# Sums by node of two successive edge blocks made in one visit to TensorE's column tiles, in two PSUM banks

## The chip, the core and the metric

The kernel runs on one core of a Trainium2 chip. The metric is the device time of one execution in microseconds (us). A core has five engines that work side by side, each with its own instruction stream: TensorE (PE in the rows; its weight loads are listed apart as PEld), VectorE (DVE), ScalarE (ACT), GpSimd (POOL) and SyncE (SP), which issues DMAs. They synchronise through semaphores: an instruction may wait until a semaphore has reached a value, and may raise one when it is done. TensorE writes its results to PSUM, which has eight banks. Each engine has a sequencer that takes the instructions in order: it carries out register arithmetic, loads of a register from memory, waits and branches itself, and hands the others to the engine. Rows with a q behind the engine's name (PEldq, DVEq) are such instructions of the sequencer.

## The reference

One layer of a graph network: 2500 nodes of 256 features, 82500 edges (both directions of 40000 edges and one loop per node), sorted by the node `dst` at which they end.

```python
h = relu(layernorm(x))
e = relu(edge @ We1 + be1) @ We2 + be2          # 82500 x 256 -> 512 -> 256
msg = relu(h[src] + e)
out_h = segment_sum(msg, dst, 2500)             # sums by node
x + (relu(((1 + eps) * h + out_h) @ Wn1 + bn1) @ Wn2 + bn2)
```

## The kernel before

**Blocks.** The edges are worked in 162 blocks of 512 (the last one shorter). For each block b, TensorE does three things:

- `M1`: the first edge layer, 24 matmuls of 512 columns. The float32 product is made of three products of a high and a low half (`hi*hi`, `hi*lo`, `lo*hi`; lines 430 to 432).
- `M2`: the second edge layer, 48 matmuls of 256 columns (lines 445 to 447), into `psM`.
- `AGG`: the sums by node. A block's edges end at nodes that lie close together, so they are summed into a window of 32 nodes. `sel` says which edge belongs to which of the 32 nodes; `sum_window` multiplies it with the messages, which are held as three bf16 pieces. The result has only 32 rows, so TensorE's 128 columns are used as four column tiles of 32, each with its own quarter of the features: 4 x 4 matmuls of 192 columns at line 458, with `tile_position=(0, t * Q)`. We call this a visit to the column tiles.

**The helpers.** ScalarE makes `hid_hi` and `hid` from the output of M1 (lines 567, 571), the high half of the transposed edges (`E_HI`, line 558) and the first piece of the messages (`MSG_HI`, line 578). VectorE transposes the edges (`TR`, line 699), makes the low halves (`HID_LO`, line 724, four pieces a block; `E_LO`, line 707, without which the next M1 cannot start), adds the gathered node rows (`MSG`, line 732) and makes the other two message pieces (line 743, semaphore `mlo_done`). GpSimd gathers node rows by an indirect DMA.

**The sums.** After a visit VectorE runs `ADD`: it sums the three pieces out of the bank `psA` (line 778) and adds them to the accumulator `acc` in SBUF for the window and the one after it (line 787, twice; semaphore `added`). Which window a block has is read at run time: `windows(b)` loads two registers of VectorE from `win_row` (lines 760, 761), and `AGG` loads one on TensorE's sequencer (line 464), the number of further windows that the block needs. `AGGX` and `ADDX` are branches (lines 478 and 794) that serve these further windows; with these inputs no block needs one, so that both only skip their bodies.

**The order.** It is written out by hand, the same for each engine at each run. In the loop TensorE does, for each block b, `M1(b)`, `AGG(b-2)`, `M2(b-1)`, `AGGX(b-2)`, so that one visit to the column tiles stands between an M1 and an M2. `AGG` waits for the messages (`mlo_done`), for `sel` (`sel_done`) and for the sums of the block before to have left the one bank `psA` (`added`). VectorE does `TR(b+1)`, `windows(b-2)`, `HID_LO(b)`, `ADD(b-2)`, `E_LO(b+1)`, `SEL(b-1)`, `MSG(b-1)`, `ADDX(b-2)` in `iteration`. Between `AGG` and `M2` TensorE's sequencer has the lines 438 (arithmetic) and 441 (the wait for `hid_lo`). PSUM's eight banks are: `psT` (2, used only before the loop, to transpose indices), `psH` (3), `psM` (2) and `psA` (1).

Of the kernel before, what the change touches and what calls it, by code (L numbers as in the profile page):

```python
# [38 lines left out]
ALU = mybir.AluOpType  # L39
# [7 lines left out]
P = 128  # L47
# [28 lines left out]
def gnn_program(nc, x, src, dst, edge, We1, be1, We2, be2, Wn1, bn1, Wn2, bn2, eps, out):  # L76
    assert SKIP * SL == JL * P - LEFT and WIN % J == 0 and BLOCKS % 2 == 0 and JL <= 2 and BLOCKS > P and EB == 4 * P
    ctx = ExitStack()
    with ctx:
        def sb(name, shape, dt=F32):  # L80
            return ctx.enter_context(nc.sbuf_tensor(name, shape, dt))
# [46 lines left out]
        summed = sb("summed", [P, FQ])  # L128
# [36 lines left out]
        psA = bank("psA", [P, PIECES, FQ])  # L165
# [239 lines left out]
        def _(pe):  # L405
# [48 lines left out]
            def sum_window(par, s, sets):  # L454

                for j in range(sets):
                    for t in range(P // Q):
                        last = nc.tensor.matmul(psA[t * Q:(t + 1) * Q, :, :], s[:, j, :],  # L458
                                                msg_top[par][:, j, :, t * FQ:(t + 1) * FQ],
                                                start=(j == 0), stop=(j == sets - 1), tile_position=(0, t * Q))  # L460
                return last

            def AGG(b, par, first=False, sets=J):
                more = pe.value_load(win_row[0:1, bass.ds(4 * b + 1, 1)], min_val=0, max_val=NW - 1)
                before = pe.snap(extra, min_val=0, max_val=BLOCKS * NW)
                pe.wait_ge(mlo_done, 2 * b + 2)
                pe.wait_ge(sel_done, b + 1)

                if not first:
                    pe.wait_ge(added, b)  # L470
                    pe.wait_ge(addedx, before + 1)
                sum_window(par, sel[par], sets).then_inc(agg_done, 1)
                return before, more

            def AGGX(b, par, state, sets=J):

                before, more = state
# [20 lines left out]
            state = AGG(0, 0, first=True)  # L498
            AGGX(0, 0, state)
# [10 lines left out]
            state = AGG(b - 2, 1)  # L510
            M2(b - 1, 0, "e")
            AGGX(b - 2, 1, state)
            M2(b, 1, "e", sets=JL)
            for par, sets in ((0, J), (1, JL)):
                state = AGG(b - 1 + par, par, sets=sets)
                AGGX(b - 1 + par, par, state, sets)
# [149 lines left out]
        def _(dve):  # L666
# [109 lines left out]
            def sum_pieces():  # L776

                return nc.vector.tensor_reduce(summed[:, :], psA[:, :, :].rearrange("p c f -> p f c"), AX.X, ALU.add)

            def ADD(b, w):  # L780
# [3 lines left out]
                sum_pieces().then_inc(sum_done, 1)  # L784
                dve.wait_ge(sum_done, b + 1)
                for w, mask in ((w_first, in_first), (w_next, in_next)):
                    last = nc.vector.scalar_tensor_tensor(window(w), summed[:, :], mask[:, bass.ds(b, 1)], window(w),
                                                          ALU.mult, ALU.add)
                last.then_inc(added, 1)

            def ADDX(b, w):

                w_first, more = w
                with dve.If(more > 0):
# [8 lines left out]
                    with dve.Fori(1, more + 1) as k:  # L803
                        dve.wait_ge(aggx_done, before + k)
                        sum_pieces().then_inc(sumx_done, 1)
                        dve.wait_ge(sumx_done, before + k)
                        w = window_at(w_first, k)
                        nc.vector.tensor_tensor(window(w), summed[:, :], window(w), ALU.add).then_inc(addedx, 1)
                        with dve.If(more > k):

                            select(k + 1)
# [109 lines left out]
            ADD(0, w)  # L921
            SEL(1, 1, first=True)
            MSG(1, 0, 1)
            ADDX(0, w)
# [10 lines left out]
            ADD(b - 2, w)  # L935
# [10 lines left out]
            ADDX(b - 2, w)  # L946
# [8 lines left out]
            ADD(b - 1, next_w)  # L955
            ADDX(b - 1, next_w)
            w_lo(2, e_in[0], KF, *w1["n"])
            w = windows(b)
            ADD(b, w)
            ADDX(b, w)  # L960
# [51 lines left out]
```

## Time and profile before

| | us |
|---|---|
| median of three runs | 2052.66 (2051.59 to 2053.08) |
| the profiled execution, its own time | 2054.36 |
| its span | 2052.5 |
| TensorE busy with matmuls | 2001.4 (98%) |
| VectorE busy | 1636.1 (80%) |
| ScalarE busy | 1220.3 (59%) |

The busy times are of one profiled execution; matmuls are pipelined, so that a busy TensorE says that matmuls follow one another, and not that each runs at its peak. The profile's chain is the work that ended last, followed back from the last instruction; its shares say on which engine the end hung. A timeline row gives the start, the duration, the engine, the line, the operation with its output and inputs, the shapes, the count (x16: sixteen such instructions merged into one row) and in brackets the idle time of the engine before it with what ended that.

### The profile page before, as it was taken

The page shows a single profiled execution, that of the slowest core. Times are in us where ns is not written, and L with a number is a line of the kernel's source. Part 1 is how long each engine was busy: PE and PEld are TensorE (multiplying, and loading weights), DVE is VectorE, ACT ScalarE, POOL GpSimd, SP SyncE. Part 2 cuts the span into 40 slices and gives each one's busy share as a digit, 9 for nine tenths or more (in the row PEclk, how much of TensorE's full clock was granted, in tenths as well). Part 3 has the DMA queues.
Part 4 walks back from the last instruction along what each step waited for, and adds up shares of the span by engine and source line. Part 5 has one row for each costly group of instructions (what it writes and reads, how often), then busy time and mean ns, then how long its engine had stood idle before and what let it go on. Part 6 is the DMA issues. An engine that isn't in the chain of part 4 may idle for free.

```text
span 2052.5 us, 45934 instructions
## 1 busy us (share of the span) xinstructions
PE 2001.4 (98%) x14584; PEld 1742.2 (85%) x14585; DVE 1636.1 (80%) x2412; ACT 1220.3 (59%) x1847; POOL 849.3 (41%) x828
## 2 busy tenths in 40 slices
PE   4899999999999999999999999999999999999969
PEld 4788888888888888888888888888888888888858
DVE  8887888888788788878878878888887887888775
ACT  4665665665666566566566656656656665665643
POOL 4544443444444444344344444434444444443410
PEclk9999999999999999999999999999999999999989
DMA  7455554444444444434444444444444444444222
GB/s 172 114 107 100 97 103 88 82 91 93 82 87 94 85 84 92 89 82 88 96 82 87 94 85 84 91 90 82 88 96 82 86 93 87 84 91 91 64 62 80
DMA packets 396737, 186.03 MB, mean 91 GB/s; under 512 B 363684, under 2 KB 375024, under 8 KB 396722
## 3 DMA queue, kind: packets, MB, share of 16 engines
q1 hardware_dynamic: 362962, 99.03, 26.6%
q0 software_dynamic: 31104, 84.98, 17.3%
q10 hardware_dynamic: 2656, 1.84, 0.4%
q8 instruction: 8, 0.13, 0.0%
q14 instruction: 7, 0.06, 0.0%
HBM read 177.95 MB, written 5.19 MB: 89 GB/s over the span
## 4 chain that ended last, share of the span: by engine, by line
PE 95%; DVE 2%; DMA 1%; SPq 1%; issue 1%; ACT 0%; POOL 0%; ACTq 0%; DVEq 0%; POOLq 0%
PE psM L445 17%; PE psM L446 15%; PE psM L447 15%; PE psH L430 15%; PE psH L432 15%; PE psH L431 15%; PE psA L458 4%; DVE xh L862 1%; DMA xh<-in_x_dram 0%; SPq L275 0%; DMA h_rows<-h_sb 0%; DVE acc L943 0%; DMA hg<-h_rows,idx_now 0%; SPq L268 0%; POOL hg L368 0%
## 5 line engine op out<-in xcount | busy, mean ns | idle before, releaser
L368 POOL DMA_INDIRECT hg<-h_rows,idx_now x648 | 796.9, 1230 | 281.5 <-issue 153.9
L445 PE MATMUL psM<-w2e_hi,hid_hi 128*128 128x256 f32 x2580 | 741.3, 287 | 2.6 <-DVE pre L732 2.6
L447 PE MATMUL psM<-w2e_hi,hid_lo 128*128 128x256 f32 x2580 | 724.5, 281 | 0.0
L446 PE MATMUL psM<-w2e_lo,hid_hi 128*128 128x256 f32 x2580 | 724.4, 281 | 0.0
L430 PE MATMUL psH<-eT_hi,w1e_hi 128*128 128x512 f32 x1296 | 516.2, 398 | 17.0 <-DVE eT_lo L707 13.9
L571 ACT ACTIVATE hid<-psH,b1e 128x512 f32<-128x512 f32 x648 | 442.7, 683 | 149.2 <-DVE hid_lo L724 149.2
L578 ACT ACTIVATE msg<-pre 128x512 f32<-128x512 f32 x322 | 203.4, 632 | 548.9 <-DVE pre L732 548.9
L724 DVE TENSOR_TENSOR hid_lo<-hid,hid_hi 128x512 fp32r<-128x512 f32 x664 | 439.5, 682 | 106.5 <-ACT hid L571 105.9
L431 PE MATMUL psH<-eT_lo,w1e_hi 128*128 128x512 f32 x1296 | 514.3, 397 | 0.0
L432 PE MATMUL psH<-eT_hi,w1e_lo 128*128 128x512 f32 x1296 | 513.8, 396 | 0.0
L445 PEld LDWEIGHTS psM<-w2e_hi,hid_hi 128*128 128x128 f32 x2580 | 487.0, 189 | 29.6 <-issue 29.5
L743 DVE TENSOR_TENSOR msg<-msg 128x1024 f32<-128x1024 f32 x324 | 395.4, 1220 | 141.1 <-ACT msg L578 123.6
L446 PEld LDWEIGHTS psM<-w2e_lo,hid_hi 128*128 128x128 f32 x2580 | 487.4, 189 | 0.0
L447 PEld LDWEIGHTS psM<-w2e_hi,hid_lo 128*128 128x128 f32 x2580 | 486.5, 189 | 0.0
L567 ACT ACTIVATE hid_hi<-psH,b1e 128x512 fp32r<-128x512 f32 x648 | 444.2, 685 | 58.1 <-PE psH L432 5.6
L362 POOL COPY idx_now<-src_col 128x4 int32 (+1 forms) x162 | 30.1, 186 | 812.5 <-DVE pre L732 802.7
L732 DVE TENSOR_TENSOR pre<-psM,hg 128x512 f32<-128x512 f32 x322 | 220.7, 686 | 108.5 <-PE psM L447 106.7
L430 PEld LDWEIGHTS psH<-eT_hi,w1e_hi 128*128 128x128 f32 x1296 | 245.3, 189 | 70.9 <-DVE eT_lo L707 13.8
L432 PEld LDWEIGHTS psH<-eT_hi,w1e_lo 128*128 128x128 f32 x1296 | 245.4, 189 | 60.1
L431 PEld LDWEIGHTS psH<-eT_lo,w1e_hi 128*128 128x128 f32 x1296 | 245.7, 190 | 52.0
L707 DVE TENSOR_TENSOR eT_lo<-eT,eT_hi 128x1024 fp32r<-128x1024 f32 x167 | 203.3, 1217 | 5.8 <-ACT eT_hi L558 5.8
L699 DVE STREAM_TRANSPOSE eT<-e_in 128x1024 f32<-128x1024 f32 x162 | 200.5, 1238 | 0.8 <-DMA e_in<-in_edge_attr_dram 0.8
(97 smaller groups left out, 838.2 us busy)
## 6 DMA issues: line engine op xcount, KB each, us to landing
e_in<-in_edge_attr_dram SPq DMA_DIRECT2D x644, 128.0 KB, 4.1
hg<-h_rows,idx_now POOLq DMA_INDIRECT x648
h_rows<-h_sb SPq DMA_DIRECT2D x5, 512.0 KB, 2.9
h_sb<-xh SPq DMA_DIRECT2D x16, 160.0 KB, 4.8
out_dram<-pre SPq DMA_DIRECT2D x9, 256.0 KB, 2.1
xh<-in_x_dram SPq DMA_DIRECT2D x4, 512.0 KB, 7.4
hg<-in_x_dram SPq DMA_DIRECT2D x4, 512.0 KB, 4.2
hg<-in_L_gnn_We_dram ACTq DMA_DIRECT2D x4, 128.0 KB, 2.7
```

The costliest lines, as they stand in the source:

```text
L368: pool.indirect_dma_start(out=hg[par][:, j, :], out_offset=None, in_=htab, in_offset=bass.IndirectOffsetOnAxis(ap=idx_now[par][:, j:j + 1] ...
L430: nc.tensor.matmul(ps, hi[:, k, c], eT_hi[par][:, k, 0:n], start=(k == 0), stop=False)
L431: nc.tensor.matmul(ps, hi[:, k, c], eT_lo[par][:, k, 0:n], start=False, stop=False)
L432: last = nc.tensor.matmul(ps, lo[:, k, c], eT_hi[par][:, k, 0:n], start=False, stop=(k == KF - 1))
L445: nc.tensor.matmul(ps, hid_hi[par][:, k, c], hi[:, k, :], start=(k == 0), stop=False)
L446: nc.tensor.matmul(ps, hid_hi[par][:, k, c], lo[:, k, :], start=False, stop=False)
L447: last = nc.tensor.matmul(ps, hid_lo[par][:, k, c], hi[:, k, :], start=False, stop=(k == KH - 1))
L567: nc.scalar.activation(hid_hi[par][:, m, 0:n], psH[H_BANK[m]][:, 0:n], ACT.Relu, bias=b1[kind][:, m:m + 1])
L571: nc.scalar.activation(hid[:, m % 2, 0:n], psH[H_BANK[m]][:, 0:n], ACT.Relu, bias=b1[kind][:, m:m + 1]).then_inc(hfull_done, 1)
L724: nc.vector.tensor_tensor(hid_lo[par][:, m, 0:n], hid[:, m % 2, 0:n], hid_hi[par][:, m, 0:n].bitcast(F32), ALU.subtract).then_inc(hlo_done, 1)
L732: nc.vector.tensor_tensor(pre[q][:, :, :], psM[q][:, :, :], hg[par][:, 2 * q:2 * q + 2, :], ALU.add).then_inc(pre_done, 1)
L743: nc.vector.tensor_tensor(m[:, 0:sets, c + 1, :], m[:, 0:sets, c, :], top[:, 0:sets, c, :], ALU.subtract).then_inc(done, 2)
```

## The change

Two blocks are now summed in one visit. TensorE's loop body covers two blocks: `M1(b)`, `M2(b-1)`, `M1(b+1)`, `AGG(b-2)`, `AGG(b-1)`, `AGGX(b-2)`, `AGGX(b-1)`, `M2(b)`. The second sum needs a bank of its own: `psA` becomes a list of two, and the first of it is the bank `psT[1]`, which the loop did not use. `summed` is doubled too. On VectorE the `windows`, `ADD` and `ADDX` of both blocks now stand in every second iteration, and `ADD` waits for the `added` of the block before. `AGG` waits for `added` one block earlier than it did.

```diff
-        psA = bank("psA", [P, PIECES, FQ])
+        psA = [psT[1][:, 0:PIECES * FQ].rearrange("p (c f) -> p c f", c=PIECES), bank("psA", [P, PIECES, FQ])]
...
             def AGG(b, par, first=False, sets=J):
                 more = pe.value_load(win_row[0:1, bass.ds(4 * b + 1, 1)], min_val=0, max_val=NW - 1)
-                before = pe.snap(extra, min_val=0, max_val=BLOCKS * NW)
                 pe.wait_ge(mlo_done, 2 * b + 2)
                 pe.wait_ge(sel_done, b + 1)
                 if not first:
-                    pe.wait_ge(added, b)
-                    pe.wait_ge(addedx, before + 1)
+                    pe.wait_ge(added, b - 1)
+                    pe.wait_ge(addedx, pe.snap(extra, min_val=0, max_val=BLOCKS * NW) + 1)
...
             with pe.Fori(0, LOOP) as i:
-                for u in range(2):
-                    b = 2 * i + 3 + u
-                    M1(b, 1 - u, "e")
-                    state = AGG(b - 2, 1 - u)
-                    M2(b - 1, u, "e")
-                    AGGX(b - 2, 1 - u, state)
+                b = 2 * i + 3
+                M1(b, 1, "e")
+                M2(b - 1, 0, "e")
+                M1(b + 1, 0, "e")
+                more_1 = AGG(b - 2, 1)
+                more_0 = AGG(b - 1, 0)
+                AGGX(b - 2, 1, more_1)
+                AGGX(b - 1, 0, more_0)
+                M2(b, 1, "e")
...
             def iteration(b, half, u):
                 TR(b + 1, half + u, 1 - u)
-                w = windows(b - 2)
+                if u == 0:
+                    w_1 = windows(b - 3)
+                    w_0 = windows(b - 2)
                 HID_LO(b, u)
-                ADD(b - 2, w)
+                if u == 0:
+                    ADD(b - 3, 1, w_1)
+                    ADD(b - 2, 0, w_0)
+                    ADDX(b - 3, 1, w_1)
+                    ADDX(b - 2, 0, w_0)
                 E_LO(b + 1, 1 - u)
                 SEL(b - 1, 1 - u)
                 MSG(b - 1, half - 1 + u, 1 - u)
-                ADDX(b - 2, w)
```

The loop runs 79 times (`LOOP`), so that 158 visits of before become 79. The first block and the last three keep a visit each.

TensorE at the visit, in the loop. Before (ISA and REGISTER_ALU are instructions of the sequencer; TENSOR_LOAD is the register load of line 464):

```order
L464 ISA
L464 TENSOR_LOAD win_row
L464 ISA x2
L465 ISA
L467 REGISTER_ALU
L471 REGISTER_ALU
L458 MATMUL psA<-msg,sel 32x192 x16
L438 ISA
L441 ISA
L445 MATMUL psM<-w2e_hi,hid_hi 128x256
```

The same place now, from the first set of sixteen on (psT is the bank of the second set; the branches skip what is left out):

```order
L458 MATMUL psA<-msg,sel 32x192 x16
L464 ISA
L464 TENSOR_LOAD win_row
L464 ISA x2
L465 REGISTER_ALU
L471 ISA
L458 MATMUL psT<-msg,sel 32x192 x16
L478 COMPARE_AND_BRANCH
...
L484 ISA
L478 COMPARE_AND_BRANCH
...
L484 ISA
L441 ISA
```

Between the sixteen matmuls of a visit and the M2 that follows there were two instructions of the sequencer; now there are the second block's load and waits, its sixteen matmuls and the branches of both blocks, which stood behind M2 before.

VectorE between the transpose and the first piece of `HID_LO`, as it stands right beside the loop, without the loop's register arithmetic. Before:

```order
L699 STREAM_TRANSPOSE eT<-e_in 128x16x2x32
L760 TENSOR_LOAD win_row
L760 ISA x2
L761 TENSOR_LOAD win_row
L761 ISA x2
L724 TENSOR_TENSOR hid_lo<-hid,hid_hi 128x512 x4
```

Now, in an iteration with sums (lines 763, 764 and 727 are the lines 760, 761 and 724 of before):

```order
L702 STREAM_TRANSPOSE eT<-e_in 128x16x2x32
L763 TENSOR_LOAD win_row
L763 ISA x2
L764 TENSOR_LOAD win_row
L764 ISA x2
L763 TENSOR_LOAD win_row
L763 ISA x2
L764 TENSOR_LOAD win_row
L764 ISA x2
L727 TENSOR_TENSOR hid_lo<-hid,hid_hi 128x512 x4
```

Four loads of a register stand ahead of `HID_LO` in every second iteration, where two stood in each.

VectorE from a block's sums to `E_LO`, in the loop. Before:

```order
L778 TENSOR_REDUCE summed<-psA 128x64
L787 ISA
L787 SCALAR_TENSOR_TENSOR acc<-summed,in_first,acc 128x64
L787 ISA
L787 SCALAR_TENSOR_TENSOR acc<-summed,in_next,acc 128x64
L704 REGISTER_ALU
L706 ISA
L707 TENSOR_TENSOR eT_lo<-eT,eT_hi 128x1024
```

Now (line 781 is 778, 793 is 787, 710 is 707; the rows left out are the rest of the first `ADD` and the skipped bodies):

```order
L781 TENSOR_REDUCE summed<-psA 128x64
...
L781 TENSOR_REDUCE summed<-psT 128x64
L793 ISA
L793 SCALAR_TENSOR_TENSOR acc<-summed,in_first,acc 128x64
L793 ISA
L793 SCALAR_TENSOR_TENSOR acc<-summed,in_next,acc 128x64
L800 COMPARE_AND_BRANCH
...
L818 ISA
L709 ISA
L710 TENSOR_TENSOR eT_lo<-eT,eT_hi 128x1024
```

A second sum and two branches have come between the first sum and `E_LO`.

## Rows read from the trace of the kernel before

**Rows 1.** The page: busy time by engine, and the chain that ended last.
```profile
PE 2001.4 (98%) x14584; PEld 1742.2 (85%) x14585; DVE 1636.1 (80%) x2412; ACT 1220.3 (59%) x1847; POOL 849.3 (41%) x828
...
PE 95%; DVE 2%; DMA 1%; SPq 1%; issue 1%; ACT 0%; POOL 0%; ACTq 0%; DVEq 0%; POOLq 0%
```

**Rows 2.** Windows, the loop's stretch: length, busy time (instructions) by engine, granted clock, DMA.
```profile
100.00:1963.00 1863.00, 1860.40 (x13729) 1620.79 (x13727) 1497.55 (x2186) 1132.45 (x1716) 798.16 (x781) 1.00 0.44 89
```

**Rows 3.** Timeline of TensorE, one visit and the M2 behind it.
```profile
1008.26 0.40 PE L431 MATMUL psH<-eT_lo,w1e_hi 128*128 128x512 f32 x1
1008.50 0.39 PE L432 MATMUL psH<-eT_hi,w1e_lo 128*128 128x512 f32 x1
1008.81 0.53 PE L458 MATMUL psA<-msg,sel 128*32 128x192 bf16 x16
1009.27 0.38 PE L445 MATMUL psM<-w2e_hi,hid_hi 128*128 128x256 f32 x1
1009.50 0.28 PE L446 MATMUL psM<-w2e_lo,hid_hi 128*128 128x256 f32 x1
...
1015.08 0.40 PE L430 MATMUL psH<-eT_hi,w1e_hi 128*128 128x512 f32 x1
```

**Rows 4.** Instructions by line, TensorE's sequencer, that visit: count, duration ns min/median/max, first and last start.
```profile
L464 PEldq FUSED_REGOPS  x2: 75/113/151, 1006.1 to 1006.5; - x2
L464 PEldq TENSOR_LOAD <-win_row x1: 299/299/299, 1006.2 to 1006.2; - x1
L464 PEldq SEQ_ASSERT  x1: 18/18/18, 1006.8 to 1006.8; - x1
...
L465 PEldq FUSED_REGOPS  x1: 56/56/56, 1006.8 to 1006.8; - x1
...
L471 PEldq ALU_OP  x1: 32/32/32, 1007.6 to 1007.6; - x1
...
L438 PEldq FUSED_REGOPS  x1: 37/37/37, 1008.8 to 1008.8; - x1
```

**Rows 5.** Instructions by line: 438 in the whole run, 458 in two other visits.
```profile
L438 PEldq ALU_OP  x79: 32/32/32, 89.6 to 1952.0; - x79
...
L458 PEld LDWEIGHTS psA<-msg,sel x16: 92/94/96, 89.6 to 89.8; 128*32 128x32 bf16 x16
...
L458 PEld LDWEIGHTS psA<-msg,sel x16: 92/94/96, 1952.0 to 1952.2; 128*32 128x32 bf16 x16
```

**Rows 6.** Instructions by line: a skipped AGGX; timeline: the first visit, with AGGX behind it.
```profile
L478 PEldq COMPARE_BRANCH  x1: 208/208/208, 1001.0 to 1001.0; - x1
...
L501 PEldq COMPARE_BRANCH  x1: 203/203/203, 1001.4 to 1001.4; - x1
...
70.91 0.53 PE L458 MATMUL psA<-msg,sel 128*32 128x192 bf16 x16
71.80 0.49 PE L430 MATMUL psH<-eT_hi,w1e_hi 128*128 128x512 f32 x1 [0.36 <-issue]
```

**Rows 7.** Instructions by line, VectorE's sequencer, `windows`; timeline of VectorE behind it.
```profile
L760 DVEq TENSOR_LOAD <-win_row x1: 308/308/308, 1006.6 to 1006.6; - x1
...
L761 DVEq TENSOR_LOAD <-win_row x1: 305/305/305, 1007.3 to 1007.3; - x1
...
1008.41 1.25 DVE L724 TENSOR_TENSOR hid_lo<-hid,hid_hi 128x512 fp32r<-128x512 f32 x2
...
1010.97 0.69 DVE L724 TENSOR_TENSOR hid_lo<-hid,hid_hi 128x512 fp32r<-128x512 f32 x1 [0.47 <-ACT hid L571]
1011.58 0.35 DVE L778 TENSOR_REDUCE summed<-psA 128x64 f32<-128x192 f32 x1
...
1012.50 1.22 DVE L707 TENSOR_TENSOR eT_lo<-eT,eT_hi 128x1024 fp32r<-128x1024 f32 x1
```

**Rows 8.** Windows behind the loop, TensorE: length, busy time (instructions), granted clock, DMA.
```profile
1960.00:1962.00 2.00, 0.40 (x4) 1.00 0.37 135
1962.00:1964.00 2.00, 0.99 (x5) 0.58 0.87 216
```

More of the change, by code:

```diff
@@ L127, in gnn_program @@
         part_q = sb("part_q", [P, 1])
-        summed = sb("summed", [P, FQ])
+        summed = [sb(f"summed{i}", [P, FQ]) for i in range(2)]
         ident = sb("ident", [P, P])
@@ L457, in sum_window @@
                     for t in range(P // Q):
-                        last = nc.tensor.matmul(psA[t * Q:(t + 1) * Q, :, :], s[:, j, :],
+                        last = nc.tensor.matmul(psA[par][t * Q:(t + 1) * Q, :, :], s[:, j, :],
                                                 msg_top[par][:, j, :, t * FQ:(t + 1) * FQ],
@@ L469, in AGG, with AGGX @@
                 if not first:
-                    pe.wait_ge(added, b)
-                    pe.wait_ge(addedx, before + 1)
+                    pe.wait_ge(added, b - 1)
+                    pe.wait_ge(addedx, pe.snap(extra, min_val=0, max_val=BLOCKS * NW) + 1)
                 sum_window(par, sel[par], sets).then_inc(agg_done, 1)
-                return before, more
-            def AGGX(b, par, state, sets=J):
-                before, more = state
+                return more
+            def AGGX(b, par, more, sets=J):
+                before = pe.snap(extra, min_val=0, max_val=BLOCKS * NW)
                 with pe.If(more > 0):
@@ L774, in SEL, with sum_pieces, ADD @@
                 nc.vector.tensor_tensor(sel[par][:, :, :], ids, wanted(b), ALU.is_equal).then_inc(sel_done, 1)
-            def sum_pieces():
-                return nc.vector.tensor_reduce(summed[:, :], psA[:, :, :].rearrange("p c f -> p f c"), AX.X, ALU.add)
-            def ADD(b, w):
+            def sum_pieces(par):
+                return nc.vector.tensor_reduce(summed[par][:, :], psA[par][:, :, :].rearrange("p c f -> p f c"),
+                                               AX.X, ALU.add)
+            def ADD(b, par, w, first=False):
                 w_first, _ = w
@@ L783, in ADD, with ADDX @@
                 dve.wait_ge(agg_done, b + 1)
-                sum_pieces().then_inc(sum_done, 1)
+                sum_pieces(par).then_inc(sum_done, 1)
                 dve.wait_ge(sum_done, b + 1)
+                if not first:
+                    dve.wait_ge(added, b)
                 for w, mask in ((w_first, in_first), (w_next, in_next)):
-                    last = nc.vector.scalar_tensor_tensor(window(w), summed[:, :], mask[:, bass.ds(b, 1)], window(w),
+                    last = nc.vector.scalar_tensor_tensor(window(w), summed[par][:, :], mask[:, bass.ds(b, 1)], window(w),
                                                           ALU.mult, ALU.add)
                 last.then_inc(added, 1)
-            def ADDX(b, w):
+            def ADDX(b, par, w):
                 w_first, more = w
@@ L920, in _ @@
             dve.wait_ge(acc_zero, 1)
-            ADD(0, w)
+            ADD(0, 0, w, first=True)
             SEL(1, 1, first=True)
             MSG(1, 0, 1)
-            ADDX(0, w)
+            ADDX(0, 0, w)
             iteration(3, 1, 1)
@@ L934, in _ @@
             HID_LO(b, 1, sets=JL)
-            ADD(b - 2, w)
+            ADD(b - 2, 1, w)
             SEL(b - 1, 0)
@@ L954, in _ @@
             MSG_REST(b, 1, JL)
[L955 to L956 removed]
+            ADD(b - 1, 0, next_w)
+            ADDX(b - 1, 0, next_w)
             w_lo(2, e_in[0], KF, *w1["n"])
             w = windows(b)
[L959 to L960 removed]
+            ADD(b, 1, w)
+            ADDX(b, 1, w)
             n_all = dve.snap(extra, min_val=0, max_val=BLOCKS * NW)
```

18 lines of the change are left out of this document (9 added, 9 removed).

## The prediction

> **What bounds the kernel now.** I read the page first: TensorE is busy with matmuls 98% of the span and stands for 95% of the chain that ended last [rows 1]. The reader should then look at the loop by itself: of 1863 us TensorE is busy 1860.4, VectorE 1498, ScalarE 1132 [rows 2]. So nothing that the other engines save is worth anything there, and whatever lengthens TensorE's own row of matmuls is paid in full. The third view is the timeline of one visit [rows 3], the fourth the instructions of TensorE's sequencer around it [rows 4]. The fourth decides this prediction, as TensorE's busy time does not show what its sequencer does.
>
> **What a visit costs now.** Matmuls of M1 follow one another at 0.24 us (1008.26 to 1008.50), so M1's last one gives way at 1008.74. The sixteen matmuls of the visit start at 1008.81, the first of M2 at 1009.27, the second at 1009.50 [rows 3]. From that second one to the next M1 at 1015.08 are 47 matmuls in 5.58 us, 0.119 each; the step from the first to the second took 0.23, 0.11 more, since the second's weights were not loaded beside an earlier matmul. A visit thus costs 0.07 + 0.46 + 0.11 = 0.64 us; two cost 1.29, and 158 of them some 102 us. The matmuls are not all of that: the sixteen weight loads start within 0.2 us [rows 5]. The change would share what is left (the gap ahead, the end of the sixteen, the unhidden load) between two blocks.
>
> A rule that bears on this: the Trainium skill, TensorEngine Tiling (Array Packing), section Key Properties, says that changing the tiling mode, and not merely the tile, drains TensorE. The trace agrees as far as it goes: M2's first matmul starts 0.46 us after the visit's. By that rule alone one drain per pair of blocks is saved.
>
> **What the sequencer does at a visit.** Line 471 (the last wait, met) is carried out at 1007.6. The instruction behind the sixteen, line 438, is carried out only at 1008.8, and the sixteen start at 1008.8 too [rows 3, 4]. Only the sixteen pairs of load and matmul lie between. So the sequencer did not get past the visit until TensorE had finished M1 and begun the visit, though it was there 1.2 us earlier. It is the same at both ends of the loop: line 438 at 89.6 and at 1952.0, the loads of these visits at 89.6 and 1952.0 [rows 5]. Now this costs little, because only line 441 stands between, and line 441 and the issue of M2 pass beside the sixteen. The load of line 464 is hidden wholly: it starts at 1006.1, 2.7 us ahead of the visit [rows 4].
>
> **The change on TensorE.** Behind the first sixteen now stand the second block's load and waits, its sixteen, two branches and line 441, and all begin only when the first sixteen do. Step by step from the first load (0):
> - released: 0.03 (between 0 and 0.1, as both starts show the same tenth in three visits).
> - lines 464, 465, 471 of the second block: 464 starts at 1006.1 and 465 at 1006.8 [rows 4], which I read as 0.75; 465 and 471 with their gaps add 0.1 each: 0.95. From below, their durations alone: 75 + 299 + 151 + 18 + 56 + 32 ns = 0.63; from above, 464 to 471, waits included: 1.5. I take 0.95, as the waits are over: this block's messages come as long after its M2 as before (an M1 lies between in both orders), and there they were ready by 1007.6.
> - handing over the second sixteen to an engine already in the column tiles: not shown; between 0 and the 0.2 in which the loads of a set start [rows 5]; 0.08.
> - two skipped branches: line 478 starts at 1001.0 and the next branch at 1001.4 [rows 6]; 0.37 each, 0.74. From below the branch's own 0.21, twice: 0.42. From above: behind the first visit, where AGGX stood ahead of M1 already, the next matmul comes 0.89 after the visit's [rows 6] where it comes after 0.46 in the loop, so 0.43 each: 0.86. Before, these branches stood behind M2 and cost nothing, because a stock of matmuls lay ahead of them.
> - line 441: 0.1 (0 to 0.2).
>
> M2's first load thus comes 1.90 after the first load of the visit, where it came after 0.46; TensorE stands still about half a microsecond before the second sixteen and again before M2. The merged visit costs 0.07 + 1.90 + 0.11 = 2.08, against 1.29 for the two. That is +0.79 per pair, times 79: +62 us. From the bounds, the stretch is 1.05 to 2.86: -0.06 to +1.75 per pair, -5 to +138 us.
>
> **The change on VectorE.** In the iteration with sums, `HID_LO` stands behind four register loads. One takes 0.7 us (1006.6 to 1007.3), and two end at about 1008.0, hidden behind the transpose; `HID_LO` started at 1008.41 [rows 7]. With four, it can be issued at 1008.1 + 1.4 = 1009.5, 1.1 us later. From its start to `E_LO` passed 4.09 us (1008.41 to 1012.50), now with a second sum in it, 0.92 (1011.58 to 1012.50), and two branches of VectorE's sequencer that are partly hidden, 0.4 (bounds 0 and 0.8, the latter by the branches on TensorE's [rows 6]). So `E_LO` starts at about 1014.9 and ends, at 1.22, at 1016.1; with TensorE's wait and load behind it, M1 can start at about 1016.3. Without any wait it starts at 1008.74 + 2.08 + 48 x 0.119 = 1016.5. The two are so close that I count 0.1 us per pair for this (0 to 0.7): +8 us (0 to 55). What is queued behind `E_LO` on VectorE (`sel`, the messages) has the whole of the next M1 to catch up, and the iteration without sums is 0.9 us shorter.
>
> **What costs nothing.** The new wait for `added` in `ADD` is on VectorE's own previous instructions. M1 directly behind M2 and M2 directly behind M1 need `E_LO` and `hid_lo` one visit (0.64 us) earlier; `E_LO` ended at 1013.7 where M1 came at 1015.08 [rows 3, 7], so 0.7 us is left. `psT[1]` is free in the loop. The block sums of the tail are as they were.
>
> **The sum.** +62 + 8 = +70 us on the execution's own 2054.4 gives 2124; the median of the runs shown lies 1.7 lower, so the forecast is 2123.
>
> **Rivals.**
> 1. *The sequencer runs ahead and the visit is shared as intended.* Then the second sixteen follow the first, add 0.3 to 0.46 us, and a pair costs about 1.0: -0.28 x 79 = -22 us, 2031. It needs `E_LO` by 1015.4 as well, 0.7 us earlier than I work out. For it: the matmuls are there to be merged. Against it: in three visits of three the sequencer stood at the sixteen until TensorE reached them, and a register load and two branches alone make 1.7 us. Chance 4%.
>    The Trainium skill, TensorE: Matmul & The Clock Gate, section on the array's sixteen sub-arrays, states that TensorE's queue holds 64 instructions. By that rule both sets (64 loads and matmuls) could be queued while M1 ends, and the time would be this rival's; rows 4 and 5 speak against it at this place.
> 2. *`E_LO` is the bound.* If TensorE's part is cheaper than I think, M1 still waits until about 1016.3, that is 0.6 us per pair more than now: +47 us, 2100. If VectorE's part is dearer (the upper bound), +0.7 over TensorE's part: 2123 + 47 = 2170. The point from which it decides is `E_LO` ending later than M2. Chance 17%, half for each side.
> 3. *The clock.* Once TensorE had been busy 0.40 of 2 us, the granted clock was 0.58 in the 2 us that followed [rows 8], so part of them at 1.2 instead of 2.4 GHz. The merged visit has two pauses of half a microsecond with matmuls between, much less idle than that. If it fell after each visit, at least 0.8 us per pair is lost: 2123 + 66 = 2189 or more. Chance 4%.
> 4. *No change to be seen*: the stretch at its lower bound and `E_LO` in time: 2053. Chance 3%.
>
> **How the numbers follow.** The forecast itself has 72%. Slower by over 0.2% (4 us, about what a measurement of this kernel can tell from no change) takes the forecast, rivals 2 and 3: 93%; faster is rival 1, 4%; the same rival 4, 3%. The unknown costs reach from 2050 to 2245, but most of them are sums of small terms; 8 times in 10 I expect 2085 to 2165, which takes in rival 2 on nearly both sides and leaves out 1, 3 and 4.
>
> **What would show it.** On the changed kernel's timeline of TensorE, the sixteen of the second set should start about 1.0 us after the first, and M2's first matmul 1.9 us after; the weight loads of line 458 and of M2's first line should be idle before them on "issue". On the sequencer, line 464 of the second block should start in the same tenth as the first set's loads. `E_LO` should end within some tenths of M1's start in every second block. I am wrong if the second sixteen follow within 0.4 us, if the branches are skipped while the sixteen still run, or if M1 waits visibly for `E_LO`.

## The result: slower by 4.85%

The changed kernel takes 2152.38 us (median of four runs, 2149.35 to 2153.07), the kernel before 2052.12 beside it (also a median of four): a ratio of 1.0485, 95% interval 1.0467 to 1.0504. Its profiled execution took 2152.95 with a span of 2151.1. The forecast of 2123 had the sign right and was 29 us short. TensorE's granted clock was the same, 0.992 over the span (0.991 before).

The profile page of the changed kernel, busy time by engine and the chain that ended last, to be read beside [rows 1]:

```profile
PE 2015.1 (94%) x14584; PEld 1754.7 (82%) x14585; DVE 1643.5 (76%) x2412; ACT 1210.2 (56%) x1847; POOL 850.2 (40%) x828
...
PE 67%; DVE 13%; DVEq 10%; issue 6%; ACT 3%; DMA 1%; SPq 1%; POOL 0%; ACTq 0%; POOLq 0%
```

Windows of the changed kernel over the loop's stretch (columns as in [rows 2]):

```profile
100.00:2060.00 1960.00, 1877.47 (x13742) 1635.52 (x13742) 1505.81 (x2186) 1125.09 (x1718) 799.03 (x781) 1.00 0.42 84
```

The same matmuls are done, at the same clock. TensorE, which stood idle 2.6 of 1863 us in [rows 2], now stands idle 82.5 of 1960, and VectorE with its sequencer holds 23% of the chain where it held 2%. So the time is not work; it is waiting, and the question is on whom.

TensorE's timeline of the changed kernel: one merged visit, the M2 behind it, and the M1 behind that. It is the counterpart of [rows 3]. An idle time that ends with "issue" is one in which the engine waited for nothing that the profile shows.

```profile
1020.52 0.40 PE L432 MATMUL psH<-eT_hi,w1e_lo 128*128 128x512 f32 x1
1020.85 0.53 PE L458 MATMUL psA<-msg,sel 128*32 128x192 bf16 x16
1021.94 0.53 PE L458 MATMUL psT<-msg,sel 128*32 128x192 bf16 x16 [0.56 <-issue]
1022.98 0.38 PE L445 MATMUL psM<-w2e_hi,hid_hi 128*128 128x256 f32 x1 [0.51 <-DVE hid_lo L727]
1023.19 0.28 PE L446 MATMUL psM<-w2e_lo,hid_hi 128*128 128x256 f32 x1
...
1028.65 0.28 PE L447 MATMUL psM<-w2e_hi,hid_lo 128*128 128x256 f32 x1
1028.89 0.49 PE L430 MATMUL psH<-eT_hi,w1e_hi 128*128 128x512 f32 x1
1029.22 0.40 PE L431 MATMUL psH<-eT_lo,w1e_hi 128*128 128x512 f32 x1
```

The second set starts 1.09 us behind the first, M2 2.13 behind it. And M1 starts 0.24 after M2's last matmul, with 0.33 to its own second matmul; the M1 of the visit's other block, which waits for nothing, needs 0.12 and 0.24.

Instructions by line on TensorE's sequencer in that visit (columns as in [rows 4]):

```profile
L464 PEldq TENSOR_LOAD <-win_row x1: 304/304/304, 1021.0 to 1021.0; - x1
...
L478 PEldq COMPARE_BRANCH  x2: 202/208/213, 1022.1 to 1022.5; - x2
```

The second block's register load starts some 0.15 behind the first set's start, and both branches start behind the second set's: the sequencer stood at the first set, as the forecast had it.

VectorE's timeline of the changed kernel in the same iteration, the counterpart of [rows 7]:

```profile
1019.29 1.24 DVE L702 STREAM_TRANSPOSE eT<-e_in 128x1024 f32<-128x1024 f32 x1
1022.03 1.29 DVE L727 TENSOR_TENSOR hid_lo<-hid,hid_hi 128x512 fp32r<-128x512 f32 x2 [1.50 <-issue]
...
1024.64 0.69 DVE L727 TENSOR_TENSOR hid_lo<-hid,hid_hi 128x512 fp32r<-128x512 f32 x1 [0.46 <-ACT hid L574]
1025.25 0.35 DVE L781 TENSOR_REDUCE summed<-psA 128x64 f32<-128x192 f32 x1
...
1027.53 1.23 DVE L710 TENSOR_TENSOR eT_lo<-eT,eT_hi 128x1024 fp32r<-128x1024 f32 x1 [0.38 <-issue]
```

VectorE stands still 1.50 us behind the transpose, until its own sequencer has made four register loads, and 0.38 for two branches. `E_LO` ends at 1028.76, and the M1 that needs it starts at 1028.89.

The waits, first of the kernel before, then of the changed one (engine, line, what it waited for: us in all, times, longest):

```profile
ACT hid L571 <- DVE hid_lo L724: 153.5, 161, 2.0
...
DVE pre L732 <- PE psM L447: 106.7, 157, 0.8
...
DVE eT_lo L707 <- ACT eT_hi L558: 5.8, 6, 1.1
```

```profile
ACT hid L574 <- DVE hid_lo L727: 293.0, 161, 2.7
...
DVE hid_lo L727 <- issue: 117.9, 79, 1.6
...
PE psT L458 <- issue: 43.5, 79, 0.6
PE psM L445 <- DVE hid_lo L727: 38.8, 78, 0.6
DVE eT_lo L710 <- ACT eT_hi L561: 32.7, 85, 1.1
...
DVE eT_lo L710 <- issue: 30.1, 79, 0.4
...
DVE pre L735 <- PE psM L447: 22.7, 78, 0.3
```

The last row of VectorE's in the second fence has a counterpart in the first that I had not read ahead of the forecast: before, VectorE waited 0.68 us in each block for M2 (106.7 in 157 times). I take this as what it had to spare; `z1_before_loads` tests it below.

Two accounts of one pair of blocks come out nearly alike. Visits follow one another every 11.94 us before (mean over the middle of the run) and every 25.11 after, so a pair costs 1.24 more; 79 of them are 98 of the 100 us.

- By TensorE: the visit costs 0.09 + 2.13 + 0.09 = 2.31 against 1.29, +1.02; M1 starts 0.12 late and has its first step 0.10 longer, +0.22. Together 1.24.
- By VectorE: new standstill of 1.49 (four loads), 0.38 (two branches) and 0.34 (`E_LO` for ScalarE, in the iteration without sums: 32.7 less the 5.8 that the kernel before has too), 2.21 in all; of the spare 1.36 a pair, 0.29 is left, so 1.07 of it is used up. 2.21 - 1.07 = 1.14; these rows leave 0.10 of the 1.24 without a place.

Which of the two sets the time, neither account says. That took experiments.

### The profile page after: what moved, and what is told of

It is laid out like the page before. It is cut to its first block, busy times and chain, and to the rows that moved or that the text cites. A ratio compares the mean times of both kernels' runs of the same rounds, so it can differ in the third digit from the quotient of the medians.

```text
span 2151.1 us, 46252 instructions
## 1 busy us (share of the span) xinstructions
PE 2015.1 (94%) x14584; PEld 1754.7 (82%) x14585; DVE 1643.5 (76%) x2412; ACT 1210.2 (56%) x1847; POOL 850.2 (40%) x828
## 4 chain that ended last, share of the span: by engine, by line
PE 67%; DVE 13%; DVEq 10%; issue 6%; ACT 3%; DMA 1%; SPq 1%; POOL 0%; ACTq 0%; POOLq 0%
PE psM L445 15%; PE psM L447 14%; PE psM L446 14%; PE psH L430 8%; PE psH L432 7%; PE psH L431 7%; DVE msg L746 5%; DVEq L763 4%; DVEq L764 4%; DVE pre L735 3%; DVE hid_lo L727 3%; ACT msg L581 2%; DVE eT L702 1%; DVE xh L868 1%; DMA xh<-in_x_dram 0%
## 5 line engine op out<-in xcount | busy, mean ns | idle before, releaser
L445 PE MATMUL psM<-w2e_hi,hid_hi 128*128 128x256 f32 x2580 | 733.7, 284 | 43.1 <-DVE hid_lo L727 38.8
L430 PE MATMUL psH<-eT_hi,w1e_hi 128*128 128x512 f32 x1296 | 521.9, 403 | 17.7 <-DVE eT_lo L710 14.2
L710 DVE TENSOR_TENSOR eT_lo<-eT,eT_hi 128x1024 fp32r<-128x1024 f32 x167 | 204.6, 1225 | 62.7 <-ACT eT_hi L561 32.7
L735 DVE TENSOR_TENSOR pre<-psM,hg 128x512 f32<-128x512 f32 x322 | 213.7, 684 | 25.8 <-PE psM L447 22.7
```

What stands on the lines that cost most here:

```text
L430: nc.tensor.matmul(ps, hi[:, k, c], eT_hi[par][:, k, 0:n], start=(k == 0), stop=False)
L445: nc.tensor.matmul(ps, hid_hi[par][:, k, c], hi[:, k, :], start=(k == 0), stop=False)
L735: nc.vector.tensor_tensor(pre[q][:, :, :], psM[q][:, :, :], hg[par][:, 2 * q:2 * q + 2, :], ALU.add).then_inc(pre_done, 1)
```

## The experiments

**First question: who bounds, TensorE's stretch or VectorE's round?** Each is relieved by itself, and then both. `x1_elo_first` moves `E_LO` ahead of the sums on VectorE:

```diff
                 HID_LO(b, u)
+                E_LO(b + 1, 1 - u)
                 if u == 0:
                     ADD(b - 3, 1, w_1)
...
-                E_LO(b + 1, 1 - u)
```

> The changed kernel with E_LO put ahead of both sums on VectorE, TensorE's stream unchanged. Theory (two separate costs, one of them M1 waiting for E_LO): only the late starts of M1 in every second block go, 0.26 us per pair of blocks, 79 pairs: -20 us, about 2132. Rival (the chain of waits is right that VectorE's four register loads and hid_lo hold up M2): those are unchanged here, so nothing is gained, 2150 to 2153.

Measured: 2156.81, ratio 1.0511 (1.0494 to 1.0529). Nothing gained. M1 behind the visit is now in time (0.12 us behind M2's last matmul, mean over the loop), but the M1 of the other block has become late: 0.37 behind M2, where it was 0.12. `E_LO`'s place is not a separate cost.

`x2_pe_hoist` leaves VectorE as in the changed kernel and takes everything off TensorE's sequencer between the sets, and between them and M2:

```diff
+            def AGG_PAIR(b):
+                mores = [pe.value_load(win_row[0:1, bass.ds(4 * c + 1, 1)], ...) for c in (b - 2, b - 1)]
+                pe.wait_ge(mlo_done, 2 * b)
...
+                sum_window(1, sel[1], J).then_inc(agg_done, 1)
+                sum_window(0, sel[0], J).then_inc(agg_done, 1)
...
-                more_1 = AGG(b - 2, 1)
-                more_0 = AGG(b - 1, 0)
+                more_1, more_0 = AGG_PAIR(b)
+                M2(b, 1, "e")
                 AGGX(b - 2, 1, more_1)
                 AGGX(b - 1, 0, more_0)
-                M2(b, 1, "e")
```

> The changed kernel with TensorE's two register loads and all waits ahead of the first set, and both branches behind M2; VectorE's order unchanged. Theory: the second set follows the first within 0.4 us and M2 comes at its old distance, yet M1 still waits for E_LO, which ends about 8 us after the M1 before it whatever TensorE does: 2140 to 2152. Rival (the sequencer's work is the whole loss): 2152 - 79 x 1.28 = about 2050. Rival (the second bank or the change between the two banks is slow): the second set still starts about 1 us after the first, 2150.

Measured: 2150.87, ratio 1.0480 (1.0462 to 1.0497), no better than the changed kernel. TensorE's timeline of this run:

```profile
416.77 0.53 PE L458 MATMUL psA<-msg,sel 128*32 128x192 bf16 x16
417.12 0.52 PE L458 MATMUL psT<-msg,sel 128*32 128x192 bf16 x16
417.57 0.39 PE L445 MATMUL psM<-w2e_hi,hid_hi 128*128 128x256 f32 x1
...
424.81 0.50 PE L430 MATMUL psH<-eT_hi,w1e_hi 128*128 128x512 f32 x1 [1.34 <-DVE eT_lo L720]
```

The stretch from the first set to M2 fell from 2.13 to 0.80 us, and the 1.34 that were won came back whole as a wait of M1 for `E_LO`. So the sequencer's work between the sets was the cause of the pauses there (and nothing in the second bank), and it was not what set the time. The release of M2's first matmul by `hid_lo`, as the timeline of the changed kernel names it, is a trap: in this run the same M2 starts 0.45 behind the second set with VectorE unchanged. The profile named the last `hid_lo` ahead in time, which belongs to the next block.

`x3_both` is `x1_elo_first` and `x2_pe_hoist` together.

> Both edits together. Theory: only now do 32 matmuls share one visit; per pair the visit costs 0.29 us less than two visits of the kernel before, -23 us against it: about 2029. Rival (the second bank is slow): above 2100. Rival (VectorE's sums now come too late for something else, such as the messages): above 2052.

Measured: 2157.00, ratio 1.0510 (1.0493 to 1.0528). A clear miss: with TensorE relieved and `E_LO` early, the time was to fall below the kernel before. Its waits:

```profile
DVE hid_lo L737 <- issue: 118.1, 80, 1.5
...
PE psH L430 <- ACT hid L584: 79.8, 81, 3.3
```

M1 is now held up in its middle by ScalarE's `hid`, which is held up by `hid_lo`, which is held up by the four loads. My theory that TensorE's stretch bounds fell here, and so did the one that `E_LO` alone does: it is VectorE's whole round that bounds, wherever `E_LO` stands in it, and the four loads are the largest new piece of it.

**Second question: is it the loads on VectorE?** `z1_before_loads` adds only such loads to the kernel before, two unused ones in every iteration:

```diff
                 w = windows(b - 2)
+                windows(b - 1)
                 HID_LO(b, u)
```

> The kernel before with one edit: on VectorE two more register loads (not used) stand behind the two of windows, ahead of hid_lo, in every iteration; TensorE's stream unchanged. New theory: VectorE's round of a block has 0.7 us to spare (its wait for M2 ahead of the first message sum); the loads push hid_lo back by 1.1 us, so 0.4 to 0.8 us per block shows: 2115 to 2175. Rival (VectorE at 80% has time to spare, TensorE's sequencer is the whole loss): 2052 to 2056.

Measured: 2134.99, ratio 1.0407 (1.0390 to 1.0425), as expected. Its waits, and TensorE's timeline:

```profile
DVE hid_lo L724 <- issue: 192.7, 158, 1.7
```

```profile
396.93 0.49 PE L430 MATMUL psH<-eT_hi,w1e_hi 128*128 128x512 f32 x1 [0.69 <-DVE eT_lo L707]
```

VectorE stands still 1.22 us a block (192.7 by 158). The kernel became longer by 84 us, 0.53 a block, and VectorE's wait for M2, 0.68 before, is gone from the waits: 1.22 - 0.68 = 0.54. So for work at this place of the round the spare was what that wait had said, on an engine that the page of the profile gives as 80% busy.

`y1_loads_apart` leaves TensorE as in the changed kernel and takes VectorE's loads apart: two stay behind the transpose, the other two come behind `E_LO`, which now stands right behind `hid_lo`.

```diff
                     w_1 = windows(b - 3)
-                    w_0 = windows(b - 2)
                 HID_LO(b, u)
+                E_LO(b + 1, 1 - u)
                 if u == 0:
+                    w_0 = windows(b - 2)
...
-                E_LO(b + 1, 1 - u)
```

> The changed kernel, TensorE's stream unchanged; on VectorE in the iteration with sums: two of the four register loads stay between the transpose and hid_lo, E_LO follows hid_lo, the other two loads stand behind E_LO, then both sums. New theory (VectorE's own round of a pair of blocks, 25.1 us, is the bound of the changed kernel; 1.5 us of it is VectorE standing still for its sequencer's loads): with those 1.5 us gone TensorE's own stretch bounds, 24.85 us per pair: 2129 to 2135. Rival (VectorE's round is bound by its waits for ScalarE, not by the loads): about 2150.

Measured: 2129.79, ratio 1.0380 (1.0363 to 1.0398). Its waits:

```profile
PE psT L458 <- issue: 44.7, 79, 0.6
DVE pre L735 <- PE psM L447: 39.2, 79, 0.6
```

The standstill of `hid_lo` is gone, VectorE has some time to spare again, and TensorE's pauses are what they were. From `x1_elo_first` this run differs only in the place of two loads, and it is 27 us shorter. M1 waits nowhere in it, so this is the price of TensorE's stretch alone: 79 us over the 2051.05 measured beside it, where the forecast had 62.

**Third question: can both be hidden?** `y2_best` is `x2_pe_hoist` with two of the four loads put where VectorE waits for ScalarE anyway, ahead of the messages, and the second block's sum behind the messages:

```diff
-                    w_0 = windows(b - 2)
                 HID_LO(b, u)
                 if u == 0:
                     ADD(b - 3, 1, w_1)
-                    ADD(b - 2, 0, w_0)
...
-                MSG(b - 1, half - 1 + u, 1 - u)
+                w_0 = MSG(b - 1, half - 1 + u, 1 - u, (lambda: windows(b - 2)) if u == 0 else None)
+                if u == 0:
+                    ADDX(b - 3, 1, w_1)
+                    ADD(b - 2, 0, w_0)
```

> Both engines: on TensorE two loads and all waits ahead of the first set and both branches behind M2; on VectorE the first block's sums stay behind hid_lo with two loads ahead of it, the second block's loads stand in the wait for ScalarE's message piece, its sums behind the messages. New theory: neither engine's sequencer is on the path, two sets share one visit, -0.29 us per pair against the kernel before: about 2029. Rival (a visit to column tiles of two sets costs as much as two visits): 2052. Rival (VectorE's round is bound elsewhere): 2100 or more.

Measured: 2054.38, ratio 1.0016 (1.0007 to 1.0026): far better than the changed kernel, and 25 us over what was expected. The second sum now stood ahead of the next transpose, and the next `E_LO` was late by so much. The timeline of TensorE shows 0.34 from M2's last matmul to M1 (0.12 where nothing is waited for), and 0.33 instead of 0.24 in M1's first step:

```profile
416.22 0.28 PE L447 MATMUL psM<-w2e_hi,hid_lo 128*128 128x256 f32 x1
416.56 0.50 PE L430 MATMUL psH<-eT_hi,w1e_hi 128*128 128x512 f32 x1
416.89 0.41 PE L431 MATMUL psH<-eT_lo,w1e_hi 128*128 128x512 f32 x1
```

`y4_better` is `x2_pe_hoist` with the loads in the gaps where VectorE waits for ScalarE's `hid`, and `E_LO` between the two sums:

```diff
                     w_1 = windows(b - 3)
+                    HID_LO(b, u, chunks=(0, 1, 2))
                     w_0 = windows(b - 2)
-                HID_LO(b, u)
-                if u == 0:
+                    HID_LO(b, u, chunks=(3,))
                     ADD(b - 3, 1, w_1)
-                    ADD(b - 2, 0, w_0)
+                else:
+                    HID_LO(b, u)
+                E_LO(b + 1, 1 - u)
+                if u == 0:
                     ADDX(b - 3, 1, w_1)
+                    ADD(b - 2, 0, w_0)
                     ADDX(b - 2, 0, w_0)
-                E_LO(b + 1, 1 - u)
```

> As y2_best on TensorE (loads and waits ahead of the first set, branches behind M2). On VectorE, in the iteration with sums: two register loads behind the transpose, the other two ahead of the last piece of hid_lo, where it waits for ScalarE; then the first block's sums, E_LO, the second block's sums behind E_LO, and only then sel and the messages. Theory: in y2_best the second block's sums stood ahead of the next transpose and pushed back the E_LO of the iteration without sums, for which M1 waited 0.33 us per pair; they now stand where VectorE waits for M2 anyway, so M1 waits nowhere and a pair takes 23.58 us against 23.88 of the kernel before: -23 us, about 2029. Rival (some other part of VectorE's round takes the place): 2045 to 2060.

Measured: 2027.66 (2027.40 to 2031.16), ratio 0.9885 (0.9869 to 0.9902): 1.2% faster than the kernel before. TensorE's timeline, then the waits:

```profile
419.47 0.53 PE L458 MATMUL psA<-msg,sel 128*32 128x192 bf16 x16
419.82 0.52 PE L458 MATMUL psT<-msg,sel 128*32 128x192 bf16 x16
420.27 0.39 PE L445 MATMUL psM<-w2e_hi,hid_hi 128*128 128x256 f32 x1
420.50 0.28 PE L446 MATMUL psM<-w2e_lo,hid_hi 128*128 128x256 f32 x1
```

```profile
DVE hid_lo L737 <- ACT hid L584: 132.8, 327, 0.9
```

The wait of `hid_lo` for issue is no longer among the waits; VectorE waits there for ScalarE, as it did before (105.9 us in 332 times), 27 us more in all. One visit costs 0.09 + 0.80 + 0.11 = 1.00 us where two cost 1.29: 0.29 x 79 = 23 us, of 24 measured. So the change's idea holds, and what it cost was where its registers are read.

**Fourth question: what are TensorE's two pieces worth by themselves, with VectorE out of the way?** `y5_load_between` is `y4_better` with the second block's load and waits put back between the sets (`AGG`, `AGG`, `M2`, then both `AGGX`).

> y4_better with one thing put back on TensorE: the second block's register load and waits stand between the two sets again (the branches stay behind M2). Theory (with VectorE out of the way TensorE's sequencer is on the path): the second set starts 1.09 us after the first, as in the changed kernel, where it came after about 0.34; +0.74 us per pair, 2028 + 59 = 2086. Rival (VectorE's order alone makes y4_better fast): 2028 to 2035.

Measured: 2085.96, ratio 1.0167 (1.0150 to 1.0184), as expected. TensorE's timeline:

```profile
405.21 0.53 PE L458 MATMUL psA<-msg,sel 128*32 128x192 bf16 x16
406.29 0.53 PE L458 MATMUL psT<-msg,sel 128*32 128x192 bf16 x16 [0.55 <-issue]
406.75 0.38 PE L445 MATMUL psM<-w2e_hi,hid_hi 128*128 128x256 f32 x1
```

1.08 instead of 0.35 between the sets: 0.73 x 79 = 58 us, and the two times differ by 58. `y6_branches_between` is `y4_better` with both branches put back between the second set and M2 (`AGG_PAIR`, both `AGGX`, `M2`).

> y4_better with the other thing put back on TensorE: both skipped branches stand between the second set and M2 (loads and waits stay ahead of the first set). Theory: they begin once the second set is handed over, and part of them passes beside it, as in x6_before_branch; M2's first load comes 0.95 to 1.15 us after the visit's first, where it comes after 0.82: +0.13 to +0.35 us per pair, 2038 to 2056. Rival (the branches pass beside the 32 matmuls altogether): 2028.

Measured: 2046.91, ratio 0.9981 (0.9971 to 0.9990). Two branches cost 19 us, 0.24 a pair, much less than their 0.74 of sequencer time. TensorE's timeline:

```profile
470.90 0.53 PE L458 MATMUL psA<-msg,sel 128*32 128x192 bf16 x16
471.94 0.38 PE L445 MATMUL psM<-w2e_hi,hid_hi 128*128 128x256 f32 x1 [0.17 <-issue]
```

M2 comes 1.04 behind the first set instead of 0.80. With no load ahead of them the branches start on the sequencer 0.2 and 0.6 behind the first set, and pass mostly beside the sums. The two pieces, 58 and 19 us, do not add up to the 102 us between `y1_loads_apart` and `y4_better`, in both of which M1 waits nowhere: with the load between the sets the first branch starts only 0.2 behind the second set, and both together then cost the other 44. `x6_before_branch` asks the same of the kernel before, with one branch between sums and M2:

```diff
                     state = AGG(b - 2, 1 - u)
-                    M2(b - 1, u, "e")
                     AGGX(b - 2, 1 - u, state)
+                    M2(b - 1, u, "e")
```

> The kernel before with one edit: the skipped branch AGGX of each block stands between the sums by node and M2, where it stood behind M2. Theory (the sequencer gets past a visit only when TensorE has begun it, and what stands behind is exposed): M2's first load comes 0.65 to 0.7 us after the visit's, where it came after 0.46; 0.2 to 0.25 us in each of 158 visits, +32 to +40 us, about 2088. Rival (branches are passed while TensorE works): 2052.

Measured: 2058.44, ratio 1.0031 (1.0018 to 1.0044): between the two theories, nearer to the rival. TensorE's timeline:

```profile
389.88 0.53 PE L458 MATMUL psA<-msg,sel 128*32 128x192 bf16 x16
390.38 0.38 PE L445 MATMUL psM<-w2e_hi,hid_hi 128*128 128x256 f32 x1
```

M2 comes 0.50 behind the visit's start, not 0.46 as in [rows 3]: 0.04 x 158 = 6 us. A skipped branch is 0.37 us of TensorE's sequencer, and all but 0.04 of it fits beside sixteen matmuls.

**Fifth question: does the sequencer really stand at the sums until TensorE reaches them?** `x8_before_load` adds one unused register load between sums and M2 to the kernel before; `x9_full_width` is the same with the sixteen matmuls of every block over all 128 columns, so that TensorE is in no column tiles at all. `x9_full_width` does not compute the sums by node.

```diff
                     state = AGG(b - 2, 1 - u)
+                    pe.value_load(win_row[0:1, bass.ds(4 * b + 1, 1)], min_val=0, max_val=NW - 1)
                     M2(b - 1, u, "e")
```

```diff
-                        last = nc.tensor.matmul(psA[t * Q:(t + 1) * Q, :, :], s[:, j, :],
+                        last = nc.tensor.matmul(psA[:, :, :], s[:, :, :].rearrange("p j q -> p (j q)"),
...
-                                                start=(j == 0), stop=(j == sets - 1), tile_position=(0, t * Q))
+                                                start=(j == 0 and t == 0),
+                                                stop=(j == sets - 1 and t == P // Q - 1))
```

> The kernel before with one edit: on TensorE one more register load (not used) stands between the sixteen matmuls of the sums and M2; VectorE unchanged. Theory (the sequencer gets past the sixteen only when TensorE has begun them): M2's first load comes about 1.0 us after the visit's, where it came after 0.46: +0.54 us in each of 158 visits, about 2137. Rival (the sequencer is ahead, as the queue of TensorE has room): 2052.

> x8_before_load (a register load behind the sixteen matmuls) with the sums' sixteen matmuls made over all 128 columns instead of four column tiles of 32; the sums by node are not computed then. Theory (it is the change to column tiles that holds the sequencer until TensorE has finished M1): without it the sequencer passes the sixteen ahead of time, the load behind them starts at least 0.5 us before the first of the sixteen, and M2 follows the sixteen without a pause. Rival (the sequencer stops at the sums for another reason, such as their waits or the number of queued instructions): the load starts in the same tenth as the first of the sixteen, as in x8_before_load.

Measured: `x8_before_load` 2129.64, ratio 1.0385 (1.0368 to 1.0403), M2 0.95 us behind the visit's start instead of 0.46; `x9_full_width` 2178.64 in a single run, longer because there M2 comes 1.33 behind the start of the sixteen. TensorE's timeline and the load on its sequencer, first in column tiles:

```profile
387.62 0.53 PE L458 MATMUL psA<-msg,sel 128*32 128x192 bf16 x16
388.57 0.38 PE L445 MATMUL psM<-w2e_hi,hid_hi 128*128 128x256 f32 x1 [0.43 <-issue]
```

```profile
L506 PEldq TENSOR_LOAD <-win_row x1: 302/302/302, 387.7 to 387.7; - x1
```

then over all columns:

```profile
397.32 1.55 PE L458 MATMUL psA<-msg,sel 128*128 128x192 bf16 x16
398.65 0.36 PE L445 MATMUL psM<-w2e_hi,hid_hi 128*128 128x256 f32 x1
```

```profile
L507 PEldq TENSOR_LOAD <-win_row x1: 302/302/302, 397.0 to 397.0; - x1
```

In column tiles the load starts 0.1 behind the first of the sixteen, over all columns 0.3 ahead of it. That M2 follows without a pause there shows nothing by itself, as the sixteen full matmuls last longer than the 0.95 for which the load held M2 up in column tiles. The lead was to be at least 0.5, so its size was missed; that it is there only without column tiles is what the run was to tell. The Trainium skill, TensorEngine Tiling (Array Packing), section Key Properties, says that a change of the tiling mode drains TensorE. These two runs agree, with this beside it: here the sequencer did not pass the sixteen before TensorE had begun them, so whatever stands behind them in program order began then too.

The traces also tell why the lead over all columns is no longer than 0.3: elsewhere the sequencer is no further ahead. When the load of `x9_full_width` runs, 16 loads and 17 matmuls ahead of it in program order have not started yet (all 126 visits between 200 and 1800 us of the span). When the skipped branch behind M2 runs in the kernel before (1001.0 in [rows 6], 2.1 us ahead of the next M1), it is again 16 and 17 (134 of 134). In column tiles line 438 runs with only 8 or 9 loads and 12 matmuls left, 0.02 behind the first load of the visit, where the first instruction of the load in `x9_full_width` runs 0.44 ahead of it. So of the 1.2 us that the sequencer stood at the visit in [rows 4], by this comparison the column tiles account for some 0.5; the rest it would have stood there over all columns too. What sets the count of 16 and 17 stays open, and the sixteen longer matmuls differ from the sixteen short ones in more than the mode.

## Why the prediction missed by 29 us, point by point

**The step that failed is the one on VectorE.** The forecast gave `E_LO` +8 us, as the small excess of one instruction's end over TensorE's own course, and added it to TensorE's part. Three things were wrong with it.

- It compared one iteration. `E_LO` was followed from a start that was assumed where the trace of before had it; but if a round of VectorE's becomes longer than the pair, every round starts where the one before ended. The question to ask was how much a whole round has to spare: 0.68 us a block, 1.36 a pair, in the wait of `pre` for M2. New standstill of 2.21 is more than that by 0.85, and by 1.14 with the 0.29 left in one of the iterations.
- It counted 1.1 us for the four loads at `HID_LO` and 0.4 for two branches, 1.5 in all. The trace has 1.49 and 0.38, and then 0.34 in the other iteration, where `E_LO` waits for ScalarE's `eT_hi`. "The iteration without sums is 0.9 us shorter" was taken as slack, and it was not to be had. `E_LO` ended 8.0 us behind M1's end (1028.76 - 1020.76); the forecast had 7.4 (1016.1 - 1008.74).
- The two engines' parts are no sum. Relieving TensorE alone leaves 2151 (`x2_pe_hoist`), relieving VectorE alone 2130 (`y1_loads_apart`), relieving both gives 2028 (`y4_better`). Each engine has a course of its own and the longer one sets the time. Rival 2 said that of `E_LO` and gave 2100 or 2170; it is this rival's mechanism that bounds, in VectorE's whole round and not in `E_LO`'s place.

**TensorE's part was the right mechanism, its size 62 us instead of 79.** Alone (`y1_loads_apart`) it stands as the forecast's second piece says: the second set 1.09 behind the first (0.03 + 0.95 + 0.08 = 1.06 forecast), held by the register load and waits. M2 comes 1.04 behind the second set where the sum has 0.74 + 0.1 (line 441, which in the code is the wait for `psM` to be read out, `pre_done`; the wait for `hid_lo` is line 438). The first branch starts only 0.2 behind that set's start; the time that the sequencer takes to issue the second sixteen and to come to line 478 had no term. 0.2 x 79 = 16 of the 17 us missing. In the changed kernel this whole part lies in the shadow of VectorE's round.

**The sum again**: 17 us short on TensorE, and VectorE's round 21 us longer than TensorE's course (2151 against 2130) where 8 was forecast. 17 + 13 = 30, of which 29 show. That the total came out as near is partly luck: 62 of the forecast's 70 us are TensorE's part, which is hidden in the changed kernel, and the round that sets its time was priced at 8. The lower end of its unknown costs is 2048 by its own terms, not 2050; nothing hangs on that.

**The other rivals.** 1, the sequencer ahead of the sums: not so in the changed kernel, and its condition, `E_LO` 0.7 us earlier, was not met either. Its time of 2031 was reached (2028) once the loads and waits had been moved, not because the sequencer got ahead. By the rule of 64 queued instructions in the Trainium skill, TensorE: Matmul & The Clock Gate, section on the array's sixteen sub-arrays, both sets could have been queued during M1; in `x8_before_load` the instruction behind sixteen pairs did not run before they began, and at the two places counted where TensorE was in no column tiles the sequencer was ahead by 33 loads and matmuls not yet started, not by 64. 3, the clock: unchanged, though TensorE stands still twice in a visit. 4: no.

**Of what was to show it**, the second set's 1.0, the load in the same tenth (1020.9 for its first instruction, 1020.85 for the set) and M2's 1.9 (2.13) came, near enough. "I am wrong if M1 waits visibly for `E_LO`" came too, by 0.22 us a pair: little to see, because of VectorE's longer round only that much is left over TensorE's own pauses. The first branch did run beside the second set (1022.1, where the set's matmuls go on to about 1022.5), but two of them in a row were still longer than it.

## What to carry to other kernels

Before adding work to an engine off the critical path, find how much of its round is spare: the waits of that engine for the bound one, per block, not its busy share. When the cost lands on two engines, price each with the other relieved; the longer course sets the time, and mending the shorter one shows nothing until the longer is mended (`x2_pe_hoist`). Register loads and branches belong where their engine waits anyway; between two sets of matmuls in column tiles a load and its waits cost 58 us here (`y5_load_between`).

## What the runs showed of the hardware that I had not expected

- One register load costs some 0.75 us of the sequencer that makes it, of which only 0.3 is the load itself. On VectorE two in a row start at 1018.9 and 1020.5 with one between; unused ones cost the kernel before 84 us on VectorE (`z1_before_loads`, two a block) and 79 on TensorE (`x8_before_load`, one a block).
- A skipped branch takes 0.37 us of TensorE's sequencer and costs TensorE 0.04 in a visit (`x6_before_branch`), since it passes beside the sums; a register load in the same place costs 0.49.
- Two banks in column tiles in one visit are no slower than one: the second sixteen follow the first after 0.35 us when nothing stands between (`x2_pe_hoist`, `y4_better`).
